# An attention and feed-forward block on eight cores: transpositions in two halves, GpSimd's split sums, earlier projection loads

## The chip, the cores and the metric

The program runs on the 8 cores of one Trainium2 chip. Each core takes one of four batch rows together with one neighbour: the pair shares the row's 4096 tokens, each core writes 2048 of them, and nothing is exchanged between cores. The metric is device time in microseconds of the slowest core.

## The reference, cut to what matters

```python
# x: [4, 4096, 4096] f32; 32 heads of 128
xn  = layernorm(x)
q, k, v = split(xn @ w_attn.T)          # w_attn [12288, 4096], rope on q and k
y   = softmax(causal(q k^T / sqrt(128))) v
y  += gating * softmax(q ak^T / 64) av            # 10 adapter keys and values a head
att = y @ w_proj.T
ffn = xn @ W.T + b + lora(xn)           # rank 8, 16, 32 or 64 chosen by a router (top 1)
out = x + att + ffn
```

## The kernel before, in words

**Stage 1 (normalise, transpose, project).** A core works on 32 tiles of 128 tokens. Its whole order is written out by hand in `stage_order` (lines from 179): a list ORDER of steps that every engine walks, each doing its own part of a step. ("x", T) is a load of tile T on SyncE's queue (L633); ("ln", T) is VectorE's normalisation: eight statistics (L968), an aggregate, a scalar add, a reciprocal and the scaling into the one staging buffer `xstg` (L983); ("sq", T) is ScalarE's square root in the middle of it (L1102); ("tr", T) is 32 transpositions on TensorE in four groups of eight (L740) into two PSUM buffers `tp`, with ScalarE copying each group into `xT` (L1111). The third group waits until the first is copied, the fourth until the second. ("mm", v, o, B) is 32 matmuls for 128 outputs o over the block B of four tiles (L762); VectorE applies the rotary embedding in four operations (L994 to L1001), and SyncE stores the result (L654). ("vv", ...) is the same for values (L772), copied and stored by ScalarE. ("ad", ...) and ("av", ...) are the adapter's keys and values (L783, L791). Weights come on GpSimd's queue into six slots of `wb` (L523), six PSUM banks are used in turn.

After the first eight tiles, a tile's normalisation and transposition are placed by `norms(n, first, span)` ahead of `single(...)`, the one-column-block visit: over a run of visits n = 0, 1, ..., tile first + k is normalised at n = k*span//8 and transposed one visit later. This happens three times: tiles 8 to 15 over 11 visits (span 10), 16 to 23 over 16 (span 15), 24 to 31 over 16 (span 13). Each such visit has two "mm" banks, in the first run an "ad" too. Tiles 12 to 15, 20 to 23 and 28 to 31 all use the single buffer `xd`; the others have two buffers (`xs`, `xh`). The load of the tile that takes a buffer over stands right behind "ln" and "sq" of the one that leaves it.

**Stage 2 (attention, with the feed-forward's matmuls between).** 32 heads, each with four groups of 512 queries and 40 pairs of key tiles (4, 8, 12 and 16 pairs in groups 0 to 3), 1280 pairs n in all. At pair n TensorE computes scores(n) (L884), then `F_COUNT[n]` matmuls of the linear layer (L862; each of the 128 linear banks has 32 and a thirty-third for LoRA, L864, that needs `bt_sb`), then the product with the values for pair n - 3 (L901). ScalarE takes the exponential into one of six `p_sb` (L1167); VectorE masks the diagonal pairs (L1049) and adds the exponentials into `sum_sb` in fp32 (L1056, L1060). The last four pairs of a group are diagonal. For a group's first pair (p = 0) VectorE adds nothing, as p = 1 adds both (group 0 copies a part, L1055). When a group's last pair e is added, GpSimd adds the two halves of `sum_sb` (L554); TensorE multiplies them by a 128x128 matrix of fp32 ones (L913) at the pair that `group_at(n, 4)` gives, ScalarE takes Ln and Exp (L1176, L1180), VectorE scales (L1068) and adds the adapter's part (L1075, TensorE's L921), and SyncE stores to `yT_scr`. `group_at(n, lag)` gives the group whose last pair is n - lag (one later for group 0). The next head's adapter scores and sums stand at pairs 33 and 36, ScalarE's and VectorE's steps for them at 34 to 38. Ahead of the loop TensorE does the first linear bank whole (`linear(33)`). GpSimd's queue loads the linear and projection weights (`load_wo`, L542), SyncE's the keys, queries, values, xf tiles (L584), and stores the linear results to `acc_scr` (L588).

**Stage 3 (projection).** 128 banks of 32 matmuls (L942), in the order of YORDER: eight token tiles for each of eight column blocks, twice. SyncE loads y tiles (`load_y`, L598) and for each bank an x and an acc_scr tile (`load_rest`, L609, L610; three buffers); VectorE adds them and the bias (L1089 to L1095), ScalarE's queue stores the output. TensorE's bank idx waits for VectorE's first add of bank idx - 4. The first `load_rest` waits for all 128 linear stores.

## Time and profile before

| | us |
|---|---|
| timed runs, median of 3 | 8363.97 |
| the three | 7768.94, 8363.97, 8557.05 |
| profiled execution | 7759.8 |
| its span (slowest core, 7) | 7758.2 |
| TensorE matmul busy | 7611.2 (98%) |
| VectorE busy | 3128.8 (40%) |
| ScalarE busy | 1662.1 (21%) |
| GpSimd busy | 301.9 (4%) |
| mean granted clock, core 7 | 0.994 |

The busy times are those of the slowest core's profile. Matmuls overlap one another, so their mean duration is longer than the distance between two of them. Timelines list instructions in order of time, like ones merged: start, length, engine, line, operation, count, and in brackets the idle time before and what ended it. "PE" is TensorE, "DVE" VectorE, "ACT" ScalarE, "POOL" GpSimd, "SPq" SyncE's queue.

### The profile page before, as it was taken

Reading aid. Unit: us, or ns where it says so; the run is one execution under the profiler, and the core shown is the slowest. Engines: PE = TensorE matmul, PEld = TensorE weight load, DVE = VectorE, ACT = ScalarE, POOL = GpSimd, SP = SyncE. Lnnn points to the kernel's source line nnn. Section 1 sums busy time; section 2 is a strip of 40 time slices with the busy share of each in tenths; the row PEclk is TensorE's granted clock in tenths of the full one; section 3 lists DMA queues with packets and bytes.
Section 4 is the critical chain, followed back from the end, with each engine's and each line's share of the span. In section 5 each row is a group of like instructions: output and inputs, shape, how many; then the busy total and the mean of one; then the engine's idle time right before and its main releaser. Section 6 shows DMA issues by size and latency. Waiting matters only on the chain.

```text
span 7758.2 us, 102716 instructions; the slowest of 8 cores (7735.7 to 7758.2 us)
## 1 busy us (share of the span) xinstructions
PE 7611.2 (98%) x37095; PEld 3537.1 (46%) x37095; DVE 3128.8 (40%) x4363; ACT 1662.1 (21%) x2218; POOL 301.9 (4%) x387
## 2 busy tenths in 40 slices
PE   7999999999999999999999999999999999989999
PEld 5544444444444444444444444444444444434444
DVE  6511111113355611111113445777777777722223
ACT  2100000000001100000000002666666666600000
POOL 0000000000000000000000000000000000000000
PEclk9999999999999999999999999999999999999999
DMA  8524222226466624222225446445535554477875
GB/s 212 118 53 95 55 52 50 52 51 119 80 127 152 138 56 113 58 57 51 52 52 111 95 95 156 134 143 153 152 125 153 153 153 131 140 195 200 219 198 161
DMA packets 417869, 904.05 MB, mean 117 GB/s; under 512 B 230560, under 2 KB 280224, under 8 KB 352800
## 3 DMA queue, kind: packets, MB, share of 16 engines
q0 software_dynamic: 36544, 336.86, 24.8%
q1 hardware_dynamic: 226192, 493.32, 19.4%
q10 hardware_dynamic: 154640, 67.30, 2.9%
q8 instruction: 309, 5.06, 0.3%
q14 instruction: 184, 1.51, 0.1%
HBM read 1049.48 MB, written 184.71 MB: 159 GB/s over the span
## 4 chain that ended last, share of the span: by engine, by line
PE 94%; DMA 4%; ACT 1%; issue 1%; DVE 0%; SPq 0%; ACTq 0%; DVEq 0%; POOLq 0%
PE ps L762 34%; PE ps L772 23%; PE f_ps L862 11%; PE pp L942 10%; PE y_ps L901 6%; PE scp L884 6%; PE aux_ps L913 1%; DMA aa<-acc_scr 1%; PE ps L783 1%; PE ps L791 1%; DMA yT_scr<-yosb 1%; ACT xT L1111 1%; DMA xf<-xT_scr 1%; PE f_ps L864 0%; DMA y<-yT_scr 0%
## 5 line engine op out<-in xcount | busy, mean ns | idle before, releaser
L762 PE MATMUL ps<-xT,wb 128*128 128x512 bf16 (+1 forms) x12288 | 2650.6, 378 | 14.1 <-DMA wb<-wqkv 11.6
L762 PEld LDWEIGHTS ps<-xT,wb 128*128 128x128 bf16 x12288 | 1200.6, 98 | 1441.2 <-issue 20.7
L772 PE MATMUL ps<-wb,xT 128*128 128x512 bf16 x8192 | 1770.8, 379 | 0.0
L1167 ACT ACTIVATE psb<-scp 128x1024 bf16<-128x1024 f32 (+3 forms) x1280 | 1130.8, 894 | 649.4 <-PE scp L884 595.8
L772 PEld LDWEIGHTS ps<-wb,xT 128*128 128x128 bf16 x8192 | 800.9, 98 | 968.1 <-issue 3.5
L1060 DVE TENSOR_TENSOR sumsb<-sumsb,psb 128x1024 f32<-128x1024 f32 (+3 forms) x1024 | 1058.8, 1034 | 227.8 <-ACT psb L1167 117.5
L862 PE MATMUL f_ps<-wosb,xf 128*128 128x512 bf16 x4096 | 1067.6, 379 | 8.9 <-DMA xf<-xT_scr 5.3
L942 PE MATMUL pp<-wosb,y 128*128 128x512 bf16 x4096 | 889.1, 380 | 27.0 <-DMA y<-yT_scr 20.1
L994 DVE TENSOR_TENSOR t2f<-ps,srtT_sb 64x512 f32<-64x512 f32 x384 | 266.1, 693 | 1432.6 <-PE ps L762 1392.0
L901 PE MATMUL y_ps<-psb,vsb 128*128 128x512 bf16 (+3 forms) x2560 | 682.2, 349 | 6.3 <-DVE psb L1049 6.2
L884 PE MATMUL scp<-qsb,ksb 128*128 128x512 bf16 (+3 forms) x2560 | 682.6, 349 | 4.8 <-ACT psb L1167 4.5
L942 PEld LDWEIGHTS pp<-wosb,y 128*128 128x128 bf16 x4096 | 401.6, 98 | 514.3 <-issue 34.4
L1129 ACT CAST stv<-ps 128x512 bf16<-128x512 f32 x256 | 150.1, 586 | 2118.0 <-PE ps L772 2118.0
L862 PEld LDWEIGHTS f_ps<-wosb,xf 128*128 128x128 bf16 x4096 | 394.6, 98 | 438.2 <-issue 23.0
L884 PEld LDWEIGHTS scp<-qsb,ksb 128*128 128x128 bf16 x2560 | 245.9, 98 | 288.4 <-issue 89.0
L901 PEld LDWEIGHTS y_ps<-psb,vsb 128*128 128x128 bf16 x2560 | 239.8, 98 | 301.2 <-issue 38.3
L1089 DVE TENSOR_TENSOR obsb<-pp,aa 128x512 f32<-128x512 f32 x128 | 88.5, 691 | 642.6 <-PE pp L942 402.9
L523 POOL DMA_DIRECT2D wb<-wqkv x224 | 121.8, 548 | 4531.6 <-PE ps L762 1940.0
L998 DVE TENSOR_TENSOR ps<-ps,cosT_sb 128x512 f32<-128x512 f32 x384 | 268.7, 700 | 40.9 <-DVE t2f L995 0.9
L1001 DVE TENSOR_TENSOR stk<-ps,t2f 128x512 bf16<-128x512 f32 x384 | 265.7, 692 | 41.8 <-DVE ps L998 2.3
L995 DVE TENSOR_TENSOR t2f<-ps,srtT_sb 64x512 f32<-64x512 f32 x384 | 262.9, 685 | 11.9
L554 POOL TENSOR_TENSOR sumsb<-sumsb 128x512 f32<-128x512 f32 x128 | 163.2, 1275 | 1842.8 <-DVE sumsb L1060 1842.8
(84 smaller groups left out, 2221.1 us busy)
## 6 DMA issues: line engine op xcount, KB each, us to landing
wb<-wqkv POOLq DMA_DIRECT2D x224, 1024.0 KB, 10.3
xf<-xT_scr SPq DMA_DIRECT2D x128, 1024.0 KB, 6.3
wosb<-wp POOLq DMA_DIRECT2D x16, 4096.0 KB, 26.1
xs<-xp SPq DMA_DIRECT2D x16, 2048.0 KB, 20.7
k_scr<-stk SPq DMA_DIRECT2D x256, 128.0 KB, 6.6
v_scr<-stv ACTq DMA_DIRECT2D x256, 128.0 KB
wosb<-wf POOLq DMA_DIRECT2D x8, 4096.0 KB, 30.9
ksb<-k_scr SPq DMA_DIRECT2D x32, 1024.0 KB, 7.2
```

The costliest lines, as they stand in the source:

```text
L762: last = q.matmul(ps[u % 6][:, t0 * 128:512], wb[:, slot, cc * 128:(cc + 1) * 128], xT[B % 4][:, t0:4, cc, :], start=(cc == 0), stop=(cc = ...
L772: last = q.matmul(ps[u % 6][:], xT[T // 4 % 4][:, T % 4, cc, :], wb[:, 0:4, cc * 128:(cc + 1) * 128], start=(cc == 0), stop=(cc == NC - 1))
L862: q.matmul(f_ps[:], xf[k % 3][:, cc, :], wo_sb[og % 2][:, cc, :], start=(cc == 0), stop=False)
L884: last = q.matmul(scp[n % 2][:, b, 0:N], k_sb[par][:, tiles[b] * 128:(tiles[b] + 1) * 128], q_sb[par][:, g * 512 + c0:(g + 1) * 512], star ...
L901: last = q.matmul(y_ps[hg % 2][:, c0:512], v_sb[par][:, tiles[b], :], p_sb[i % 6][:, b, 0:N], start=(p == 0 and b == 0), stop=(p == 4 * g ...
L942: last = q.matmul(pp[idx % 4][:], y3[y_slot(tb)][:, cc, :], wo_sb[w % 2][:, cc, :], start=(cc == 0), stop=(cc == NC - 1))
L994: q.tensor_mul(t2[0:64, :], p[64:128, :], srtT[64:128, c0:c0 + 512]).then_inc(s_dve, 1)
L995: q.tensor_mul(t2[64:128, :], p[0:64, :], srtT[0:64, c0:c0 + 512]).then_inc(s_dve, 1)
L998: q.tensor_mul(p[:], p[:], cosT[:, c0:c0 + 512]).then_inc(s_dve, 1)
L1001: q.tensor_add(stk[n % 3][:], p[:], t2[:]).then_inc(s_evd, 1)
L1060: q.tensor_add(sum_sb[hg % 2][:, :, c0:512], sum_sb[hg % 2][:, :, c0:512], p_sb[n % 6][:, :, 0:N]).then_inc(s_sum, 1)
L1167: q.activation(p_sb[n % 6][:, :, 0:N], scp[n % 2][:, :, 0:N], AF.Exp, bias=EXPB, scale=S128).then_inc(s_ex, 1)
```

## The change

It has four parts. (1) The step "tr" becomes two, ("tr", T, 0) and ("tr", T, 1), of two groups each; `norms` goes into `single`, which puts the first half ahead of the visit's first "mm" bank and the second half behind it; "ln" stays ahead of the first bank, while "sq" and the load "x" move behind it and behind the second half. (2) For groups 0 to 2 GpSimd splits the sum into three bf16 parts (add, copy, subtract, copy, subtract), and TensorE multiplies each by bf16 ones in one accumulation, four pairs later than before (for group 0: `group_at` now adds 4 where it added 1, so three more); the chain from there, ScalarE's and VectorE's steps, moves with it, and the next head's adapter steps go to pairs 36 to 39. Group 3 is left as it was. (3) 32 instead of 33 linear matmuls stand ahead of the loop; the thirty-third follows in the loop, with its copy on ScalarE and its store. (4) SyncE loads y tiles 1 to 3 and the first three x and acc_scr tiles right after the attention loop, ahead of the last two linear stores; each `load_rest` waits only for the linear store of its own tile; the load of weights 9 waits for y tile 3.

```diff
-        def norms(n, first, span):
-
-            order.extend(("tr", first + k) for k in range(8) if k * span // 8 + 1 == n)
-            for k in range(8):
-                if k * span // 8 == n:
-                    ln(first + k, X_NEXT[first + k])
-
-        def single(o, slot, blocks, prefix, normed):
+        def single(o, slot, blocks, prefix, normed, n=None, first=0, span=1):
             v = visit([o], slot, normed)
-            order.extend(("mm", v, o, B) for B in blocks)
+            turned = [first + k for k in range(8) if n is not None and k * span // 8 + 1 == n]
+            begun = [first + k for k in range(8) if n is not None and k * span // 8 == n]
+            order.extend(("tr", T, 0) for T in turned)
+            order.extend(("ln", T) for T in begun)
+            order.append(("mm", v, o, blocks[0]))
+            order.extend(("tr", T, 1) for T in turned)
+            for T in begun:
+                order.extend([("sq", T)] + ([("x", X_NEXT[T])] if X_NEXT[T] is not None else []))
+            order.extend(("mm", v, o, B) for B in blocks[1:])
...
-            e = n - lag - (g == 0)
+            e = n - lag - 4 * (g < 3)
...
-        counts, ends, done, used, rest = [], {-1: 0}, 33, 33 * 512.0, True
+        counts, ends, done, used, rest = [], {}, 32, 32 * 512.0, False
...
                 elif w <= 9:
                     q.wait_ge(s_f, NT3 * (w - 1))
+                    if w == 9:
+                        q.wait_ge(s_y3[y_slot(3)], 16)
...
-                    q.tensor_add(sum_sb[hg % 2][:, 0, :], sum_sb[hg % 2][:, 0, :], sum_sb[hg % 2][:, 1, :]).then_inc(s_fold, 1)
+                    if g == 3:
+                        q.tensor_add(sum_sb[hg % 2][:, 0, :], sum_sb[hg % 2][:, 0, :], sum_sb[hg % 2][:, 1, :]).then_inc(s_fold, 1)
+                    else:
+                        total, rest = sum_sb[hg % 2][:, 0, :], sum_sb[hg % 2][:, 1, :]
+                        if hg >= 1:
+                            q.wait_ge(s_rs, hg)
+                        q.tensor_add(total, total, rest).then_inc(s_part, 1)
+                        q.wait_ge(s_part, n_part + 1)
+                        q.tensor_copy(part_sb[:, 0, :], total).then_inc(s_part, 1)
+                        q.wait_ge(s_part, n_part + 2)
+                        q.tensor_sub(rest, total, part_sb[:, 0, :]).then_inc(s_part, 1)
+                        q.wait_ge(s_part, n_part + 3)
+                        q.tensor_copy(part_sb[:, 1, :], rest).then_inc(s_part, 1)
+                        q.wait_ge(s_part, n_part + 4)
+                        q.tensor_sub(part_sb[:, 2, :], rest, part_sb[:, 1, :]).then_inc(s_fold, 1)
+                        n_part += 4
...
-                if idx == 0:
-                    for par in range(2):
-                        q.wait_ge(s_fst[par], 16 * (NF // 2))
+                k = og * NT3 + tb
+                q.wait_ge(s_fst[k % 2], 16 * (k // 2 + 1))
...
-            load_y(1)
+            for tb in range(1, 4):
+                load_y(tb)
+            for idx in range(3):
+                load_rest(idx)
             for k in range(F_IN, NF):
                 if k + 3 < NF:
                     load_xf(k + 3)
                 store_lin(k)
-            load_y(2)
-            load_y(3)
-            load_rest(0)
-            load_rest(1)
-            load_rest(2)
...
-            linear(33)
+            linear(32)
...
-                    q.matmul(aux_ps[:], ones_f[:], sum_sb[hg % 2][:, 0, :], start=True, stop=True).then_inc(s_rs, 1)
+                    if hg % 4 == 3:
+                        q.matmul(aux_ps[:], ones_f[:], sum_sb[hg % 2][:, 0, :], start=True, stop=True).then_inc(s_rs, 1)
+                    else:
+                        for i in range(3):
+                            last = q.matmul(aux_ps[:], ones_b[:], part_sb[:, i, :], start=(i == 0), stop=(i == 2))
+                        last.then_inc(s_rs, 1)
```

## Rows read from the trace of the kernel before

**Rows 1.** List of the cores.

```profile
core 7: 7758.2 us, clock 0.994
```

**Rows 2.** The page's chain that ended last, by engine.

```profile
PE 94%; DMA 4%; ACT 1%; issue 1%; DVE 0%; SPq 0%; ACTq 0%; DVEq 0%; POOLq 0%
```

**Rows 3.** TensorE's waits: total us, times, longest.

```profile
PE tp L740 <- ACT xT L1111: 35.2, 61, 1.0
...
PE pp L942 <- DMA y<-yT_scr: 20.1, 1, 20.1
...
PE f_ps L864 <- DMA btsb<-BTm: 9.0, 1, 9.0
...
PE f_ps L862 <- DMA xf<-xT_scr: 5.3, 1, 5.3
```

**Rows 4.** Timeline of TensorE, first run of tiles (8 to 15).

```profile
185.08 1.07 PE L740 MATMUL tp<-idb,xstg 128*128 128x128 bf16 x16
...
188.08 0.61 PE L740 MATMUL tp<-idb,xstg 128*128 128x128 bf16 x8 [0.31 <-ACT xT L1111]
188.52 13.98 PE L762 MATMUL ps<-xT,wb 128*128 128x512 bf16 x64
```

**Rows 5.** Timeline of TensorE, second run of tiles (16 to 23).

```profile
2236.68 1.06 PE L740 MATMUL tp<-idb,xstg 128*128 128x128 bf16 x16
...
2239.90 13.98 PE L762 MATMUL ps<-xT,wb 128*128 128x512 bf16 x64
```

**Rows 6.** Timeline of SyncE's queue, the loads of tiles 13 and 14.

```profile
253.04 0.33 SPq L633 DMA_DIRECT2D xd<-xp  x1
256.08 4.38 SPq L654 DMA_DIRECT2D k_scr<-stk  x2
271.40 0.33 SPq L633 DMA_DIRECT2D xd<-xp  x1
```

**Rows 7.** Timeline of VectorE, the statistics of tile 13.

```profile
262.54 4.85 DVE L968 BATCH_NORM_STATS2 stats<-xd 128x6 f32<-128x512 f32 x8 [2.46 <-DMA xd<-xp]
```

**Rows 8.** Timeline of TensorE, tile 30.

```profile
2658.35 1.87 PE L740 MATMUL tp<-idb,xstg 128*128 128x128 bf16 x16 [2.87 <-DVE xstg L983]
```

**Rows 9.** Timeline of TensorE in attention, a group's sum with ones.

```profile
5411.74 1.02 PE L913 MATMUL aux_ps<-sumsb,ones_f 128*128 128x512 f32 x2
5412.60 0.59 PE L884 MATMUL scp<-qsb,ksb 128*128 128x512 bf16 x2
```

**Rows 10.** Timeline of GpSimd, one group's add.

```profile
4892.05 1.26 POOL L554 TENSOR_TENSOR sumsb<-sumsb 128x512 f32<-128x512 f32 x1 [24.21 <-DVE sumsb L1060]
```

**Rows 11.** The attention loop: from:to, length, busy (x instructions) by engine, clock, DMA.

```profile
4763.00:6802.00 2039.00, 2022.50 (x9700) 939.41 (x9698) 1526.17 (x2007) 1360.48 (x1746) 165.71 (x134) 1.00 0.48 145
```

**Rows 12.** Timeline of VectorE around that add.

```profile
4891.02 0.28 DVE L1049 TENSOR_TENSOR psb<-psb,mksb 128x256 bf16<-128x256 bf16 x1
...
4892.18 1.27 DVE L1049 TENSOR_TENSOR psb<-psb,mksb 128x256 bf16<-128x256 bf16 x1 [0.28 <-ACT psb L1167]
```

**Rows 13.** VectorE's waits for other engines, 600 us of attention (5100 to 5700).

```profile
DVE sumsb L1060 <- ACT psb L1167: 35.7, 66, 1.9
DVE sumsb L1056 <- ACT psb L1167: 34.0, 29, 2.2
DVE ynsb L1068 <- ACT rirsb L1180: 29.8, 11, 3.8
...
DVE psb L1049 <- ACT psb L1167: 7.7, 14, 1.8
```

**Rows 14.** The chain that ended last, in order of time: start, length.

```profile
4752.55 40.47 DMA xf<-xT_scr
...
6838.35 32.52 DMA y<-yT_scr
```

**Rows 15.** Timeline of SyncE's queue after the attention loop.

```profile
6822.40 0.45 SPq L598 DMA_DIRECT2D y<-yT_scr  x1
```

**Rows 16.** Timeline of VectorE in the projection, bank 3.

```profile
6898.19 0.69 DVE L1089 TENSOR_TENSOR obsb<-pp,aa 128x512 f32<-128x512 f32 x1 [14.84 <-DMA aa<-acc_scr]
```

More of the change, by code:

```diff
@@ L88, in _ @@
             q.memset(ones_f[:], 1.0)
+            q.memset(ones_b[:], 1.0)
     es1 = ExitStack()
@@ L237, in stage_order @@
         early("mm", 1, 0)
-        order += [("tr", 4), ("sq", 5), ("ln", 7), ("x", 9)]
+        order += [("tr", 4, 0), ("tr", 4, 1), ("sq", 5), ("ln", 7), ("x", 9)]
         early("mm", 2, 0)
-        order += [("tr", 5), ("sq", 6)]
+        order += [("tr", 5, 0), ("tr", 5, 1), ("sq", 6)]
         early("mm", 3, 0)
-        order += [("tr", 6), ("sq", 7)]
+        order += [("tr", 6, 0), ("tr", 6, 1), ("sq", 7)]
         early("mm", 4, 0)
@@ L245, in stage_order @@
             early("mh", k, 1)
-        order.append(("tr", 7))
+        order += [("tr", 7, 0), ("tr", 7, 1)]
         for k in range(5):
@@ L252, in stage_order @@
         for n, o in enumerate(EARLY[5:]):
-            norms(n, 8, 10)
-            single(o, n % 3, (0, 1), True, 0)
+            single(o, n % 3, (0, 1), True, 0, n, 8, 10)
         for half in range(2):
@@ L258, in stage_order @@
                 for n, o in enumerate(EARLY):
-                    if n >= 1:
-                        norms(n - 1, 24, 13)
                     if n == 3:
                         order.append(("tab", 3))
-                    single(o, n % 3, (4, 5), False, 0)
+                    single(o, n % 3, (4, 5), False, 0, n - 1, 24, 13)
             for n in range(8):
@@ L283, in stage_order @@
             for n, o in enumerate(EARLY):
-                if half == 0:
-                    norms(n, 16, 15)
                 if half == 1 and n == 13:
@@ L289, in stage_order @@
                     order.append(("akt",))
-                single(o, n % 3 if half == 0 else n % 6, (b + 2, b + 3), False, 64 * (half + 1))
+                single(o, n % 3 if half == 0 else n % 6, (b + 2, b + 3), False, 64 * (half + 1),
+                       n if half == 0 else None, 16, 15)
             if half == 0:
@@ L404, in build_program @@
     s_fold = sem("sums_folded")
+    s_part = sem("sums_split")
     s_rs = sem("sums_pe")
@@ L544, in _ @@
             load_wo(1)
-            w_next = 2
+            w_next, n_part = 2, 0
             for n in range(NSL):
@@ L734, in _ @@
                     q.wait_ge(s_ln, T + 1)
-                    for j in range(4):
+                    for j in range(2 * e[2], 2 * e[2] + 2):
                         n = 4 * T + j
@@ L1078, in _ @@
                     adapter_fill(h)
-                h = next_head_at(n, 38)
+                h = next_head_at(n, 39)
                 if h is not None:
@@ L1104, in _ @@
                     T = e[1]
-                    if T >= 16 and T % 4 == 0:
+                    if T >= 16 and T % 4 == 0 and e[2] == 0:
                         q.wait_ge(s_u, LAST_OF_BLOCK[T // 4 - 4])
                         q.wait_ge(s_xTs, 16 * 8)
-                    for j in range(4):
+                    for j in range(2 * e[2], 2 * e[2] + 2):
                         n = 4 * T + j
```

19 lines of the change are left out of this document (10 added, 9 removed).

## The prediction

> **What bounds the kernel now.** The first view is the list of cores: all eight end within 0.3% of one another, so one core's trace stands for the chip [rows 1]. The page's chain of waits is 94% TensorE [rows 2]; the reader is to see that time is won only where TensorE has less to do or waits less. The list of TensorE's waits then gives what can be won without removing work: 35.2 us behind ScalarE's copies of transposed tiles, 20.1 for the projection's input, 9.0 for the LoRA weights and 5.3 for an xf tile [rows 3]. The timelines of the single places, and VectorE's own waits inside the attention stage, price the rest.
>
> All sums start from the profiled execution, 7759.8 us with a span of 7758.2. The three timed runs before lie at 7768.94, 8363.97 and 8557.05; the profiled one is 0.1% under the lowest and 7.2% under the median. I forecast a run of the profiled kind and say nothing of what lifts the other two.
>
> **Transpositions in two halves.** A tile is turned in four groups of eight transpositions, but there are two PSUM buffers, so groups three and four wait for ScalarE's copies of one and two. In the first stretch (tiles 8 to 15) the tile costs 188.52 - 185.08 = 3.44 us [rows 4]; in the later two 3.22 [rows 5]. Without waits a group takes 0.44 (188.08 to 188.52), four take 1.77. With a projection's bank (32 matmuls, 13.98/64 x 32 = 7.0 us) between the halves, the copies are hidden. That saves 1.67 us for 8 tiles and 1.45 for 16: 36.6 us. The eight earliest tiles keep their halves together and gain nothing.
>
> The halving moves two things. The square root now stands on ScalarE behind the copies of the second half; VectorE's normalisation of the next tile waits for that half anyway (the staging buffer is one), and still ends some 4 us before its own transposition, so this costs nothing. The load of the next x tile is worse: on SyncE's queue it stood ahead of the store of the block's first bank and now stands behind it, and that store waits for VectorE's four operations after the normalisation. The rows have the load at 253.04 and the store at 256.08 [rows 6]; the load will come 3.4 us later (3.04 and the store's own 0.33). Most tiles have a second buffer or a free block to cover it. The tiles in xd (12 to 15, 20 to 23, 28 to 31) share one buffer. There the cycle is now load 9.5 (253.04 to the first statistics at 262.54 [rows 7]) and normalisation 8.9 (to the next load at 271.40), 18.4 us against a TensorE step of 19.2 (64 matmuls of 13.9, an adapter bank of 1.9, the 3.44 of a tile [rows 4]). It becomes 18.4 + 3.4 = 21.8 against 17.6. Tile 13 has room; tile 14 would be ready at 296.5 where its transposition is due at 293.7, tile 15 at 318.2 against 314.1: 6.9 us of new waits. In the last stretch tile 30 already waits 2.87 us [rows 8]; its load comes 3.4 later and TensorE 1.45 earlier, so 4.9 us more. After that wait the sixteen transpositions took 1.87 us instead of 1.06 [rows 5, 8], the granted clock being at its lower level; I add 2 us for three such restarts. Together +14 us, with ends 0 (another load in the way is as fast) and +26 (each of six xd tiles late by 4.4). Net of this part: -22.6, range -36.6 to -10.
>
> **Sums on bf16 parts.** The fp32 matmul with ones takes 5412.60 - 5411.74 = 0.86 us [rows 9]; three bf16 ones take 3 x 0.217 = 0.65. For 96 of the 128 groups this saves 0.21 x 96 = 20.5 us, all on TensorE's path. The price is on GpSimd: one add becomes add, copy, subtract, copy, subtract, 384 more instructions, each waiting for the one before. An add takes 1.26 [rows 10]. No row has a GpSimd copy; it has one input where the add has two, so I bound it by 0.3 (VectorE's 0.28 for half the elements is the fastest elementwise row there is) and 1.26, and take 0.65, half of the add. By the Trainium skill's GPSIMD Engine Reference, section "Performance versus the Vector engine", a good one-input loop needs about 0.77 us for 512 elements; by that figure, an estimate, the two copies would add 0.24 to a group. The chain is then 3 x 1.26 + 2 x 0.65 + 5 x 0.1 = 5.6 us, and the sum's matmul is moved four pairs later (three in group 0), 4 x 1.59 (2039 us over 1280 pairs [rows 11]) = 6.4 us. With four of VectorE's sums let in between its steps it is 5.6 + 4 x 1.1 = 10.0 us. From the scores of a group's last pair to the end of the moved matmul's pair there are nearly nine pairs, 14 us, less some 3 for exponential, mask and add: 11 us, so TensorE just doesn't wait.
>
> GpSimd and VectorE do not run freely side by side. GpSimd's add runs from 4892.05 to 4893.31 [rows 10]; VectorE's mask operation, started at 4892.18, lasts 1.27 instead of 0.28 and ends just behind it [rows 12]. So a VectorE operation with both inputs in SBUF waits out a GpSimd one, and the sums and masks are of that kind. The Trainium skill says so as a rule (SBUF — State Buffer, section "Who interferes with whom"): whoever issues first has the shared pair for the whole instruction; the trace agrees. Price: an operation of VectorE that is met loses at most 1.26, and about 0.9 where its own start-up is hidden in the wait. VectorE waits for other engines 35.7 + 34.0 + 29.8 + 7.7 = 107.2 us in 600 [rows 13], 11.4 us in a head of 63.7 (2039/32). A chain that blocks it for c us costs 3c a head. All five blocked at full length: c = 6.3, 18.9 a head, too much. None: 0. I take 2.3: after a group's last pair comes a pair for which VectorE adds nothing (p = 0), and the first two or three GpSimd operations fall in it; the last two or three each meet a sum. 3 x 2.3 = 6.9 is under 11.4, and buffers (six of psb, three pairs to the mask's deadline) carry a lag of 2 us. I allow 3 us of new waits over the stage. Net: -17.5.
>
> The adapter's steps, moved by three pairs, keep their distances and are costed at nothing; what hides them is TensorE's linear matmuls, and lost cover would cost 0.4 us a head.
>
> **The start of attention.** The thirty-third linear matmul moves behind eight pairs, so the 9.0 us wait for the LoRA weights goes. What is late next is the xf tile of the third linear bank: issued at 4752.55, landed 40.47 later [rows 14], and TensorE already waits 5.3 us for it [rows 3]. Its landing is set by the loads around it, which don't move; TensorE merely arrives some 9 us sooner. Same work lies before that wait, so I take 0, with ends -12 (9.0 and the slow clock after it) and +3.
>
> **The projection's loads.** y tiles 2 and 3 are issued at 6838.35, after the last linear stores, land 32.5 us later [rows 14] beside a 4 MB weight load, and TensorE waits 20.1 us. Now tiles 1 to 3 are issued together at 6822.4, where tile 1 already was [rows 15], and the weight load waits for the third. Three tiles (3 MB) and 1.75 MB behind them, at the 6 MB in 32.5 us that the old pair had with the weights, take 26 us: landed by 6848, due at 6851. So the 20.1 us and some 2.7 us of slow clock go. What is late next: the other five y tiles, weights 9 and the fourth aa tile. Five MB of y and 4 of weights are moved from about 6840 at the same rate, ending near 6889; then the fourth aa tile, which VectorE already awaited for 14.84 us [rows 16], and for which the eighth bank stops, due at 6885. I put 10 to 11 us back: net -12, ends 0 and -23.
>
> **Sum.** 7759.8 - 22.6 - 17.5 + 0 - 12 = 7707.7; I say 7708, 0.67% less.
>
> **Rivals.**
> First, VectorE becomes the bound through GpSimd's longer hold (slower than before). Place: every head. VectorE needs 63.7 - 11.4 + 3c against a TensorE head of 63.1; from c = 3.6 it decides, and from c = 4.2 it has eaten the other parts' 34.6 us (1.1 a head over the old 63.7). At c = 4.5 the head is 65.8, 2.1 x 32 = 67 more, 7793; at 6.3 it is 71.2, +240, and 7759.8 - 34.6 + 240 = 7965. For it: the blocking [rows 10, 12] and the unpriced copies. Against: the empty pair after each group, and 11.4 us of room.
> Second, the waits only move: the late x loads and the crowd of projection loads give back nearly all. Transpositions -10, projection 0, sums -17.5: 7732. For it: xd's cycle of 21.8 over 17.6.
> Third, the covers hold: the start gives 9, the projection 22.8, sums 20.5, transpositions 22.6: 7685. For it: cores where the xf wait is absent; against: the slowest core has it.
>
> **How the numbers follow.** Forecast 0.60 (own range 7690 to 7735), first rival 0.14, second 0.17, third 0.09. The range 7675 to 7800 holds the second and third whole and the first up to c = 4.5; about 0.12 lies outside. A measurement of this kernel tells about 2% (155 us) from no change. Faster by that would need 155 us where all parts at their best give 92: 0.02. Slower by that needs c above 5.7: 0.05. Within: 0.93.
>
> **What would show it.** Right: TensorE's 35.2 us behind ScalarE's copies falls to some 3; the line of ones has 96 x 3 bf16 matmuls 0.217 apart; 20.1 and 9.0 us are gone from its waits; new waits of some 4 us for VectorE's normalisation stand at tiles 14, 15 and 30; the xf wait has grown to about 15 us; VectorE's waits on ScalarE in attention fall from 107 toward 65 us in 600, and TensorE's waits there stay under 5. Wrong: TensorE waits for the folded or split sums or for masks in every head; GpSimd's copies take over 1.3 us; the tail still waits over 15 us.

## The result, and the profile after

The changed kernel's timed runs that count lie at 7727.67, 7729.01 and 7731.58 us, those of the kernel before beside them at 7765.48 to 7768.94. The ratio is 0.9952, with a 95% interval of 0.9934 to 0.9970: faster by half a per cent and clear of the spread of these runs, but far inside the 2% that tell. The profiled execution took 7727.67 where 7759.8 stood before, 32.1 us less; the forecast was 7708, 52 less. In many runs of this program the cores of one die are held at a lower clock for a while; from such a run only the cores of the other die are used below.

The list of cores: within one execution half of the cores end some 30 us later than the rest.

```profile
core 2: 7726.1 us, clock 0.995
core 3: 7691.6 us, clock 0.996
```

Rows 1's core 7 was also one of its execution's late cores, so late cores are compared with late cores. TensorE's waits, in the same columns as [rows 3]:

```profile
PE tp L759 <- DVE xstg L1007: 53.0, 6, 23.8
PE f_ps L881 <- DMA xf<-xT_scr: 14.5, 2, 10.8
PE pp L966 <- DMA y<-yT_scr: 13.7, 1, 13.7
...
PE pp L966 <- DVE obsb L1113: 8.4, 1, 8.4
PE tp L759 <- ACT xT L1135: 7.6, 14, 1.0
```

The wait behind ScalarE's copies fell from 35.2 to 7.6. All of the 7.6 stands at the eight earliest tiles, which keep their halves together; at the 24 others nothing is left. What rose is the top line: the wait for VectorE's normalised tile, 32.0 in three pieces before (24.3 of it at the very first tile), is 53.0 in six (23.8 at the first tile).

Where the time went, from the starts of matmuls (the scores' and the projection's first; pair k's scores are records 2k + 1 and 2k + 2 of their line):

| stretch, late core | before (core 7) | after (core 2) | difference |
|---|---|---|---|
| start to first scores | 4759.4 | 4737.0 | -22.4 |
| head 0 (pairs 0 to 39) | 67.1 | 77.8 | +10.7 |
| heads 1 to 30 | 1913.4 | 1899.3 | -14.1 |
| head 31, to its last scores | 61.9 | 61.3 | -0.6 |
| to the projection's first matmul | 35.1 | 35.1 | 0 |
| projection, first to last matmul | 915.8 | 910.2 | -5.6 |
| total | | | -32.0 |

The scores' line shows where the heads begin and end (min/median/max ns, first and last start), first of before, then of after:

```profile
L884 PE MATMUL scp<-qsb,ksb x2560: 219/379/634, 4759.4 to 6801.9; 128*128 128x512 bf16 x137, 128*128 128x128 bf16 x20, 128*128 128x256 bf16 x20, 128*128 128x384 bf16 x20
```

```profile
L903 PE MATMUL scp<-qsb,ksb x2560: 216/379/524, 4737.0 to 6775.3; 128*128 128x512 bf16 x137, 128*128 128x128 bf16 x20, 128*128 128x256 bf16 x20, 128*128 128x384 bf16 x20
```

Of the first row's 22.4 us, 9.6 lie between the first linear matmul and the first scores (17.0 before, 7.5 after): the wait for the LoRA weights, which now comes in the loop and is down from 9.0 to 0.5. The first linear matmul itself starts at 4729.5 instead of 4742.4, so stage 1 gave 12.8.

**Stage 1.** The timeline of TensorE in the first run of tiles, where [rows 4] had one piece of 3.44 us a tile:

```profile
182.64 1.07 PE L759 MATMUL tp<-idb,xstg 128*128 128x128 bf16 x16
183.54 7.07 PE L781 MATMUL ps<-xT,wb 128*128 128x512 bf16 x32
190.45 1.06 PE L759 MATMUL tp<-idb,xstg 128*128 128x128 bf16 x16
...
271.74 1.05 PE L759 MATMUL tp<-idb,xstg 128*128 128x128 bf16 x16 [2.88 <-DVE xstg L1007]
...
298.15 1.86 PE L759 MATMUL tp<-idb,xstg 128*128 128x128 bf16 x16 [8.76 <-DVE xstg L1007]
```

A half costs 183.54 - 182.64 = 0.90 us without any wait, as forecast. But at tiles 13, 14 and 15 three waits, 2.88, 8.76 and 2.35 (the third at 319.72), take back 14.0, where 6.9 was forecast; in the third run tile 30 waits 10.35 where it waited 2.87 [rows 8]. SyncE's queue and VectorE show why, beside [rows 6, 7]:

```profile
249.13 0.39 SPq L654 DMA_DIRECT2D xd<-xp  x1
...
275.01 0.39 SPq L654 DMA_DIRECT2D xd<-xp  x1
```

```profile
262.69 4.84 DVE L992 BATCH_NORM_STATS2 stats<-xd 128x6 f32<-128x512 f32 x8 [9.98 <-DMA xd<-xp]
289.10 4.84 DVE L992 BATCH_NORM_STATS2 stats<-xd 128x6 f32<-128x512 f32 x8 [11.46 <-DMA xd<-xp]
```

From issue to first statistics the load of an xd tile takes 13.56 and 14.09 us, where it took 9.5. That it is issued late was in the sum; that it lasts 4 us longer was not.

What the duration goes with can be read in the kernel before, on the same core. Three of its xd loads, in the second run of tiles, have a 1 MB weight load issued 1.9 to 2.4 us behind them on GpSimd's queue, and land after 12.7 to 13.3 us; those of the first run, with the weight load 6.1 to 7.9 us behind, land after 9.1 to 9.4. One of the three:

```profile
L633 SPq DMA_DIRECT2D xd<-xp x1: 333/333/333, 2344.7 to 2344.7; - x1
...
DMA to landing us min/median/max: 13.3/13.3/13.3
```

```profile
2346.95 0.53 POOL L523 DMA_DIRECT2D wb<-wqkv  x1 [13.28 <-PE ps L762]
```

The store that now stands right ahead of the load on SyncE's queue is not what makes it slow: tile 15's load, issued 0.41 us behind such a store at 301.42, with no weight load near, lands after 9.1 us.

**Attention.** One of GpSimd's chains whole, and the first copy of the next group's:

```profile
5110.14 1.26 POOL L567 TENSOR_TENSOR sumsb<-sumsb 128x512 f32<-128x512 f32 x1 [12.60 <-DVE sumsb L1084]
5111.54 1.42 POOL L569 CAST partsb<-sumsb 128x512 bf16<-128x512 f32 x1
5113.11 1.95 POOL L571 TENSOR_TENSOR sumsb<-sumsb,partsb 128x512 f32<-128x512 f32 x1
5115.18 1.42 POOL L573 CAST partsb<-sumsb 128x512 bf16<-128x512 f32 x1
5116.75 2.08 POOL L575 TENSOR_TENSOR partsb<-sumsb,partsb 128x512 bf16<-128x512 f32 x1
...
5141.20 0.61 POOL L569 CAST partsb<-sumsb 128x512 bf16<-128x512 f32 x1
```

A copy takes 0.61 or 1.42, and a subtraction 1.16 (at 5141.96 in the next chain) or 1.95: where VectorE is adding, an operation costs GpSimd 0.8 us more. The chain above, a third group's, lasts 5118.83 - 5110.14 = 8.69 us and ends 0.33 before the sum's matmuls:

```profile
5119.16 0.81 PE L936 MATMUL aux_ps<-partsb,ones_b 128*128 128x512 bf16 x3
5119.81 0.59 PE L903 MATMUL scp<-qsb,ksb 128*128 128x512 bf16 x2
```

The three take 5119.81 - 5119.16 = 0.65, as forecast, and over the whole stage TensorE waits 1.6 us in four pieces for them. VectorE's waits in 5100 to 5700, beside [rows 13]:

```profile
DVE ynsb L1092 <- ACT rirsb L1203: 45.1, 17, 4.0
...
DVE sumsb L1080 <- ACT psb L1190: 13.6, 26, 1.6
DVE pa2sb L981 <- ACT riasb L1172: 7.6, 8, 1.3
DVE psb L1073 <- ACT psb L1190: 4.0, 9, 0.7
```

They sum to 70.3 (107.2 before), and VectorE's busy time in that window is 487.96 where it was 451.98: 36 us more in 9.4 heads, 3.8 a head, 1.3 a group. The forecast had allowed 2.3 for the lock, that is for VectorE and GpSimd holding each other up.

**Start and projection.** The chain that ended last holds the two transfers of [rows 14] again:

```profile
4738.71 41.99 DMA xf<-xT_scr
6811.81 39.89 DMA y<-yT_scr
```

The wait for y is now for tile 4, the first behind the last linear stores, at the projection's fifth bank. With the addends' 8.4 TensorE waits 22.1 us in the projection, where it waited 20.1 + 6.9 = 27.0.

### The profile page after: what moved, and what is told of

It is laid out like the page before. It is cut to its first block, busy times and chain, and to the rows that moved or that the text cites. A ratio compares the mean times of both kernels' runs of the same rounds, so it can differ in the third digit from the quotient of the medians.

```text
span 7726.1 us, 103931 instructions; the slowest of 8 cores (7688.3 to 7726.1 us)
## 1 busy us (share of the span) xinstructions
PE 7586.8 (98%) x37191; PEld 3524.4 (46%) x37191; DVE 3239.9 (42%) x4364; ACT 1659.3 (21%) x2218; POOL 832.2 (11%) x771
## 4 chain that ended last, share of the span: by engine, by line
PE 93%; DMA 3%; DVE 1%; issue 1%; ACT 1%; POOL 0%; SPq 0%; ACTq 0%; DVEq 0%; POOLq 0%
PE ps L781 33%; PE ps L791 23%; PE f_ps L881 11%; PE pp L966 10%; PE y_ps L920 6%; PE scp L903 5%; DMA aa<-acc_scr 1%; PE aux_ps L936 1%; PE ps L810 1%; DMA xd<-xp 1%; PE ps L802 1%; DMA xf<-xT_scr 1%; PE tp L759 1%; DMA y<-yT_scr 1%; PE f_ps L883 0%
## 5 line engine op out<-in xcount | busy, mean ns | idle before, releaser
L781 PEld LDWEIGHTS ps<-xT,wb 128*128 128x128 bf16 x12288 | 1199.5, 98 | 1436.8 <-issue 22.4
L1084 DVE TENSOR_TENSOR sumsb<-sumsb,psb 128x1024 f32<-128x1024 f32 (+3 forms) x1024 | 1138.6, 1112 | 126.1 <-DVE psb L1073 80.4
L881 PE MATMUL f_ps<-wosb,xf 128*128 128x512 bf16 x4096 | 1069.3, 380 | 19.1 <-DMA xf<-xT_scr 14.5
L966 PE MATMUL pp<-wosb,y 128*128 128x512 bf16 x4096 | 888.5, 380 | 22.0 <-DMA y<-yT_scr 13.7
L567 POOL TENSOR_TENSOR sumsb<-sumsb 128x512 f32<-128x512 f32 x96 | 121.5, 1266 | 798.3 <-DVE sumsb L1084 717.8
```

What stands on the lines that cost most here:

```text
L781: last = q.matmul(ps[u % 6][:, t0 * 128:512], wb[:, slot, cc * 128:(cc + 1) * 128], xT[B % 4][:, t0:4, cc, :], start=(cc == 0), stop=(cc = ...
L881: q.matmul(f_ps[:], xf[k % 3][:, cc, :], wo_sb[og % 2][:, cc, :], start=(cc == 0), stop=False)
L966: last = q.matmul(pp[idx % 4][:], y3[y_slot(tb)][:, cc, :], wo_sb[w % 2][:, cc, :], start=(cc == 0), stop=(cc == NC - 1))
L1084: q.tensor_add(sum_sb[hg % 2][:, :, c0:512], sum_sb[hg % 2][:, :, c0:512], p_sb[n % 6][:, :, 0:N]).then_inc(s_sum, 1)
```

## The experiments

Experiments 1 to 4, 5 to 8, and 9 and 10 ran on three chips, with the kernel before beside them. Its best execution was 7769.63 us on the second chip and 7763.27 on the third, so a difference of a few us between experiments on two chips says little.

**1. The x load's place.**

```diff
+            order.extend(("x", X_NEXT[T]) for T in begun if X_NEXT[T] is not None)
             order.append(("mm", v, o, blocks[0]))
             order.extend(("tr", T, 1) for T in turned)
-            for T in begun:
-                order.extend([("sq", T)] + ([("x", X_NEXT[T])] if X_NEXT[T] is not None else []))
+            order.extend(("sq", T) for T in begun)
```

> The changed kernel with the next x tile's load put back ahead of the visit's first bank (ahead of its store on SyncE's queue); the square root stays behind the second half. If the waits of 2.9, 8.8, 2.4 and 10.4 us for the normalisation of tiles 13 to 15 and 30 come from the load's place, the first three go (under 1 us each), the last shrinks to 4 to 5 (2.9 before, and TensorE is 1.4 there sooner), and the span falls by 18 to 22 us, to about 7706. If they come from the square root standing behind the copies, or from the single staging buffer, they stay and the span is that of the changed kernel, 7726 within 5.

Core 6 of it, a late one:

```profile
PE tp L759 <- DVE xstg L1007: 35.1, 5, 23.4
```

```profile
245.14 0.33 SPq L654 DMA_DIRECT2D xd<-xp  x1
```

```profile
254.56 4.85 DVE L992 BATCH_NORM_STATS2 stats<-xd 128x6 f32<-128x512 f32 x8 [2.40 <-DMA xd<-xp]
```

The load takes 254.56 - 245.14 = 9.42 again, the weight load being 6.1 us behind it (251.27), the three waits of the first run are gone, tile 30 waits 3.83, and the first scores start at 4719.5 instead of 4737.0. So stage 1 gives 12.8 + 17.5 = 30.3 us of the 36.6 of the halves, and the load's place had cost 17.5 of them. The theory of the load's place holds; the square root and the staging buffer, left as they were, are not the cause. The late cores' spans are 7700.7 and 7706.2 against 7718.2 to 7726.1.

**2. The y tile that came late.** The loads of y tiles 4 and 5 are put ahead of the last linear stores.

```diff
-            for tb in range(1, 4):
+            for tb in range(1, 6):
                 load_y(tb)
```

> The changed kernel with y tiles 4 and 5 loaded together with 1 to 3, ahead of the first x and acc_scr tiles and of the last two linear stores. If the 13.7 us wait for y tile 4 comes from its being issued after the last linear store, beside the 4 MB of weights 9, it goes and the span falls by about 10 us, to 7716. If the queues together are at their limit there, the same wait appears 7 to 14 us later, at y tile 6 or 7 or at weights 9, and the span stays at 7726 within 4.

The late cores end at 7716.9 and 7715.7, which is the theory's number, but not for its reason. Their projection takes 904.4 and 905.1 us, against 904.7 to 910.2 (mean 907.1) on four late cores of the changed kernel; more of the difference lies in head 0 (73.1 and 74.1 instead of 74.4 to 78.2), which the edit doesn't touch. On the second of them the wait for y is gone and waits for the addends have grown in its place:

```profile
PE pp L966 <- DVE obsb L1113: 16.1, 4, 8.4
```

(8.4 in one piece before the edit.) Some 2 us for 13.7 removed, on the cores that set the time: putting one of this stretch's loads ahead makes another late.

**3. The chain made longer.** The copy, subtraction, copy and subtraction are done twice on the same data, nine GpSimd operations a group.

```diff
+                        for k in range(2):
+                            q.wait_ge(s_part, n_part + 4 * k + 1)
+                            q.tensor_copy(part_sb[:, 0, :], total).then_inc(s_part, 1)
...
+                        n_part += 8
```

> The changed kernel with the last four of GpSimd's five operations done twice over (same values): 9 operations a group. In 600 us of attention VectorE's waits for others fell from 107 (before) to 73 us, 1.3 us a group for five operations. The forecast's first rival says VectorE becomes the bound: by this price its waits fall to about 45 and TensorE would still not be bound by it. But the chain grows from 6.8 us of operations to 12.3, past the 11 us that it has: TensorE then waits for the split sums (L936's line) 1 to 3 us in each of 96 groups, and the span grows by 100 to 290 us. If neither holds, the span stays within 10 of 7726; if VectorE is the bound, TensorE waits for masks and exponentials, not for the split sums.

Cores 6 and 7 are undisturbed from the first scores on: heads 1 to 30 take 2406.6 and 2406.2 us instead of 1899.3, and core 6 waits thus:

```profile
PE aux_ps L937 <- POOL partsb L576: 389.8, 96, 7.4
```

All 96 groups wait, 4.1 us each; that is 12.2 of the 16.9 us that a head has grown by, and the granted clock of 0.93 in this stage (1.00 in the changed kernel's) goes with the rest. TensorE waits for the chain itself. The first rival's mechanism, VectorE falling behind through the lock, doesn't appear: from 5300 to 5900 VectorE's waits for ScalarE sum to 143.2 us, twice the 70.3 of the changed kernel in its 600. The expectation had them fall to 45. It missed that the slower TensorE leaves VectorE more room, so this run shows that the chain becomes the bound first, and not what nine operations would do to VectorE by themselves.

**4. The later places alone.** The places as in the changed kernel, but GpSimd only adds and TensorE does one fp32 matmul, as before.

```diff
-                    if g == 3:
+                    if g <= 3:
                         q.tensor_add(sum_sb[hg % 2][:, 0, :], ...
...
-                    if hg % 4 == 3:
+                    if hg >= 0:
                         q.matmul(aux_ps[:], ones_f[:], ...
```

> The changed kernel with its later places kept, but GpSimd only adds in every group and TensorE multiplies the fp32 sum by fp32 ones (0.86 us), as before. The attention loop shrank by 15 us in the changed kernel where 96 x 0.21 = 20.5 were to be had. If the other 5 us are lost to VectorE being held up by GpSimd, this kernel's loop is 15 us longer than the changed one's and its waits for exponentials return from 9.8 to about 5 us. If they are lost to the later places of the steps, it is 20 us longer and those waits stay. Span 7741 against 7746.

The late cores end at 7738.2 and 7743.8. The mean of heads 5 to 30, on cores without a stall in them, is 63.75 us (cores 5 and 6), against 63.49 before (cores 3 and 6; 63.50 to 63.70 on the others) and 63.25 after (all eight): the later places cost 0.26 a head, and the bf16 parts then give 0.50, of the 0.65 that the matmuls themselves save. So the sums are worth 16 us over 32 heads if the places are taken as given, and 8 net of them. Of the two theories' signs each has one: heads 1 to 30 are 15.0 us longer than in the changed kernel (the first's number), and TensorE's waits for exponentials stay, 9.5 against 9.8 (the second's). Both causes are there. The stall of head 4, below, is gone here too, so it didn't go with the bf16 parts; whether the later places or another part of the change took it was not tried.

**5. The second and third xf tile ahead of head 1's loads.**

```diff
+            load_xf(1)
+            load_xf(2)
             load_head(1)
             load_av(1)
-            load_xf(1)
-            load_xf(2)
```

> Edit: the second and third tile of the linear (xf) are loaded ahead of head 1's q, k, v and adapter values; all else as in the changed kernel. My theory: TensorE's two waits for xf after the first scores (10.77 and 3.70 us in the changed kernel, 5.3 in the kernel before) are there because SyncE puts xf behind head 1's loads, which nothing wants for another 60 us. Then they fall from 14.5 to under 3, head 0 of the late cores from 77.8 to 65 to 68 us, the late cores' spans by 8 to 12 us (7719 to about 7709). Rival 1, the traffic: the loads of xf, the adapter and the weights share the queues at this moment and the sum of bytes sets the end: then the wait turns up again under other names (wb, btsb, head 1's q or k) and the span falls by under 3 us. Rival 2: it falls on the late cores, and the early cores, which have head 0 at 61 us, get nothing, so that both classes end together.

Times of 7727.21 to 7732.66, ratio 0.9947 (0.9929 to 0.9965): no different from the changed kernel's 0.9952. Yet the wait that it was aimed at is gone from every core, and head 0 of the slowest (core 3) takes 65.6 instead of 77.8. Its heads 1 to 30 take 1916.8 instead of 1899.3. Of these 17.5 us, 6.1 are one head, 29, at 69.4 instead of 63.3; the rest lies in smaller stalls. Neither theory had said that. SyncE's queue there, first in this kernel, then in the changed one at the same pairs:

```profile
6596.33 11.18 SPq L606 DMA_DIRECT2D xf<-xT_scr  x1
6607.60 4.44 SPq L610 DMA_DIRECT2D acc_scr<-fasb  x1
```

```profile
6596.62 8.34 SPq L606 DMA_DIRECT2D xf<-xT_scr  x1
6605.06 2.63 SPq L610 DMA_DIRECT2D acc_scr<-fasb  x1
```

```profile
6616.53 3.57 PE L881 MATMUL f_ps<-wosb,xf 128*128 128x512 bf16 x8 [3.06 <-ACT fasb L1178]
```

Behind a head's keys, queries and values the issue of one more load is held for 8 to 11 us; 3 us more of it and a linear's store is late, ScalarE can't reuse the buffer, and TensorE stops for 3.06 us and runs on at a lower granted clock (0.78 in the 10 us that hold the stop, 0.88 in the next 10). The kernel before has a stall of the same family in head 4 (70.8 us against 63.5), which is 7 of the 14.1 us that the heads gained. Here it is a store that takes long: issued at 5029.44, it lands 27.36 us later, VectorE waits 7.72 us for its buffer, and the mask that TensorE needs comes late. The held issue at 5038.87 stands behind that store and falls into the same crowd of loads:

```profile
5029.44 0.37 SPq L689 DMA_DIRECT2D yT_scr<-yosb  x1
...
5038.87 13.46 SPq L584 DMA_DIRECT2D xf<-xT_scr  x1
```

```profile
5056.90 0.69 DVE L1075 TENSOR_TENSOR yosb<-ynsb,aux_ps 128x512 bf16<-128x512 f32 x1 [7.72 <-DMA yT_scr<-yosb]
```

```profile
5060.40 1.01 PE L901 MATMUL y_ps<-psb,vsb 128*128 128x512 bf16 x2 [5.34 <-DVE psb L1049]
```

**6. The old places with the new sums.** Every step is put back to the pair that it has in the kernel before; the split stays.

```diff
-            e = n - lag - 4 * (g < 3)
+            e = n - lag - (g == 0)
...
-                h = next_head_at(n, 36)
+                h = next_head_at(n, 33)
```

> Edit: the sums are split on GpSimd in bf16 parts as in the changed kernel, but every step around them stands at the place that the kernel before gives it (sum, inverse, adapter value and store 3 to 4 pairs earlier, the adapter's scores, exponential and inverse 2 to 3 pairs earlier). My theory: the split's chain of five dependent operations took 6.8 to 8.7 us from VectorE's last addition, of which the kernel before needs only the first 1.3, and its later places leave 5.0 to 5.5 us of slack for the first group and the two next have 5.0 and 0; taken back by 4.9 to 6.5 us, TensorE waits 0 to 1.5 us for two groups of a head and 6 to 7 for the third: 6 to 9 us in each head, some 200 to 290 us in all, TensorE's waits named after partsb, the execution at 7930 to 8020. Rival, what the places cost by themselves: with fp32 sums kept at the later places a head took 63.75 us against 63.49; if the split's chain were covered at the early places too, taking them back would give a head 62.8 to 63.0 us and the execution about 7715.

8077.01 us in the one run made, slower than either theory gave. Core 6:

```profile
PE aux_ps L936 <- POOL partsb L575: 260.6, 69, 7.1
```

```profile
5517.38 1.01 PE L936 MATMUL aux_ps<-partsb,ones_b 128*128 128x512 bf16 x2 [4.55 <-POOL partsb L575]
5518.61 1.06 PE L903 MATMUL scp<-qsb,ksb 128*128 128x512 bf16 x2 [0.22 <-issue]
```

The waits are the 6 to 9 us a head of the theory (260.6 / 32 = 8.1), but heads 1 to 30 take 2226.0 instead of 1899.3, 10.9 more each. The waits, most of them 2.4 to 5 us, are followed by slow matmuls: two scores that take 0.59 at full clock take 1.06 behind the wait shown, the granted clock is 0.50 from 5517 to 5520 and 1.00 again from 5523, and 0.95 over the stage. By these numbers a wait on TensorE costs a third more than its length here. The later places are what the split can't do without; at 0.26 a head they are cheap.

**7. The projection's loads thinned.** y 4 and 5 behind the first three sets of addends and ahead of the stores, y 8 only after the 21st set.

```diff
+            for tb in range(4, 6):
+                load_y(tb)
             for k in range(F_IN, NF):
...
-            for tb in range(4, 9):
+            for tb in range(6, 8):
                 load_y(tb)
...
+                if idx == 20:
+                    load_y(8)
```

> Edit in the projection's loads alone: y tiles 4 and 5 are loaded ahead of the last three linear stores but behind the first three sets of addends, tiles 6 and 7 behind the stores, and tile 8, which the 65th bank is the first to read, only after the 21st set of addends. My theory: what was late in the projection is not one tile but everything queued in the 12 us after the last linear store (y tiles 4 to 8, 2.5 MB, beside two weight loads); with 0.5 MB taken out of it and y 4 and 5 ahead, TensorE's waits there, 13.7 for y and 8.4 for the addends in the changed kernel (0 and 16.1 with y 4 and 5 merely ahead), fall to under 6 together, the projection from 910 to 900 us on a late core, the span by 8 to 12 us. Rival: the whole traffic of that stretch is the bound, the waits move to the weights (wosb) or to y tiles 6 and 7, and the span falls by 2 to 4 us, as with y 4 and 5 ahead.

The slowest core of an undisturbed die is at 7715.9 to 7744.5 in six executions, with a median of 7724.6; in the changed kernel at 7719.2 to 7730.0 in eight, median 7725.2. The projection takes 905.0 and 911.0 on the two late cores of die 0 (904.7 to 910.2 in the changed kernel) and 893.3 and 895.0 on the early ones (900 to 902). So the early cores gain 6 us or so and the late ones, which set the time, nothing that can be told: the theory's 10 is not there, and even the rival's 2 to 4 isn't shown. On core 3 the wait for y is 11.8 and that for the addends 8.6; tile 8 was not what made the others late. (A y tile is 1 MB, so tiles 4 to 8 are 5 MB; the expectation took them for 2.5.)

**8. Three moves together** (1, 5 and 7).

> All three moves of loads together: x loads ahead of the first block's matmuls, xf ahead of head 1's loads, y 4 and 5 ahead and 8 late; no instruction is added or taken out. If the three places are independent, as I hold, the spans of the late cores fall by the sum, 13 + 10 + 8 = about 31 us (7726 to 7695, ratio to the kernel before 0.991 instead of 0.995), with stage 1's waits for x statistics at 35 instead of 52 us. Rival: the end of stage 1 and the start of the attention are one chain, in which the x loads' gain was already partly given back; then the sum is 20 us or less and the xf wait stays above 5 us.

7701.03 to 7706.49 in five runs, ratio 0.9914 (0.9897 to 0.9931): some 66 us less than the kernel before, and by the two ratios some 30 less than the changed one (0.9952 - 0.9914 = 0.0038 of 7768; the two intervals just don't meet, and the two kernels were not timed side by side). That is most of the theory's 31 and more than the rival's 20. What is left on core 3, the slowest:

```profile
PE pp L970 <- DMA y<-yT_scr: 9.7, 1, 9.7
PE pp L970 <- DVE obsb L1117: 9.0, 1, 9.0
PE f_ps L885 <- ACT fasb L1182: 8.0, 14, 3.3
```

The xf wait is gone, but heads 1 to 30 take 1911.5, with head 29 at 68.4.

**9. Two moves** (1 and 7, xf back behind head 1's loads).

> As the kernel with three moves (7701 to 7705 us), but xf 1 and 2 stay behind head 1's loads. With xf ahead alone, head 0 of the late cores lost 12 us (77.8 to 65.6) and the attention's 30 middle heads gained up to 17 (1899.3 to 1916.8), so that the whole stood still. Theory, that the gain is given back: the late cores' pause in head 0 keeps their heads' loads 26 us behind the early cores' ones; without it the loads of all cores fall together, SyncE's queue is held for 11.2 us instead of 8.3 at a head's loads, and a linear's store comes late. Then with two moves the waits for xf are back (10 to 15 us), the middle heads fall to 1899 to 1902 on all cores and the time is that of three moves within 3 us, 7699 to 7707. Rival: the two are unconnected and the middle heads' stalls come by chance from one execution or chip to the next; then two moves cost the 10 us again, 7710 to 7716.

7710.07, 7720.41 and 7724.02, ratio 0.9928 (0.9905 to 0.9951). Heads 1 to 30 take 1899.2 to 1900.0 on all eight cores, head 0 of the late ones 74.8 to 77.1, as the theory had it. But it isn't the whole story: in experiment 7, on experiment 5's chip and without the xf move, the undisturbed cores' heads 1 to 30 take 1904.4 to 1908.4, and core 3's xf load at the same place is held 11.21 us (6595.00). So the xf move adds to the stalls and is not their only source. The time itself came out at the rival's and above. A reason that has nothing to do with either is in the first stage: cores 0, 1, 4 and 5 lose some 25 us in the first 250 us of the program (the 601st matmul of L785, the projections' line, starts at 250.4 on core 0 and at 224.5 on core 2), at a lower granted clock. The windows from 150 to 170, first core 0, then core 3:

```profile
150.00:170.00 20.00, 20.00 (x119) 10.10 (x117) 11.04 (x20) 0.71 (x3) 0.00 (x0) 0.81 0.45 112
```

```profile
150.00:170.00 20.00, 20.00 (x129) 10.36 (x128) 17.55 (x28) 2.38 (x4) 1.56 (x3) 1.00 0.76 250
```

The late cores without it (2 and 7) end at 7692.5 and 7695.7. The kernel before, too, had executions of 7779.88 to 7792.69 beside 7763.27 to 7770.52 on this chip, so such a jump need not be the edit's doing; it was not tried. If the two cores without it are taken, 7692 to 7696 against 7763 before on that chip, two moves are about as good as three; by the timed runs that is not shown.

**10. Three moves, and each linear's store ahead of the xf load.**

```diff
+                    store_lin(k)
                     if k + 3 < NF:
                         load_xf(k + 3)
-                    store_lin(k)
```

> As the kernel with three moves (7701 to 7705 us), but in the attention each linear's store is issued ahead of the load of the next xf but two, not behind it. Theory: in head 29 of the late cores TensorE waits 3.1 to 3.3 us, and the head takes 68.4 instead of 63.3, because ScalarE can't copy a linear into a buffer whose store stood behind an xf load that was held 11.2 us in SyncE's queue (6596.33) and was then held 4.4 us itself. With the store ahead, the stall of head 29 falls under 1.5 us, the 30 middle heads of a late core from 1904 to 1911 to 1900 to 1905, and the time by 4 to 7, to about 7697. Rival: what holds the queue holds whichever instruction comes next, here the store itself; the stall stays within 1.5 us and the time within 3 us of 7701 to 7705. Slower than 7708 if xf then comes late.

7693.91, 7694.24, 7695.94 and 7718.17; ratio 0.9909 (0.9889 to 0.9929), the same as three moves. Core 1 has head 29 at 69.3 still:

```profile
6562.82 9.78 SPq L610 DMA_DIRECT2D acc_scr<-fasb  x1
6572.69 3.88 SPq L606 DMA_DIRECT2D xf<-xT_scr  x1
```

```profile
6581.73 3.57 PE L885 MATMUL f_ps<-wosb,xf 128*128 128x512 bf16 x8 [2.95 <-DMA xf<-xT_scr]
```

The rival holds in its mechanism: whichever instruction comes next is held, here the store for 9.78, and now xf comes late by the 2.95 us that the buffer did before.

## Why the prediction came out as it did

The time was forecast at 7708 and came at 7727.67 from the same kind of run, inside the range and inside the likeliest case's own. The sign was right, the size was 32 of 52 us, and the second rival's 7732, that the waits only move, lies nearer. The total is also helped by one thing that no term named, the stall of head 4. In us against the kernel before, on the late cores:

| term | forecast | measured |
|---|---|---|
| transpositions | -22.6 | -12.8 |
| sums | -17.5 | -8 |
| head 4's stall | 0 | -7 |
| start of attention | 0 | +1 |
| projection | -12 | -5.6 |

**Transpositions: the saving right, the load's term mis-sized.** A half costs 0.90, so the 36.6 are there. The load's term was put at +14 and measured 36.6 - 12.8 = 23.8. Experiment 1 gives the load's place 17.5 of them; part of the rest are tiles that TensorE now reaches sooner (in experiment 1 2.61 us of waits are left at 2270.01 and 3.83 at tile 30, against 2.87 at tile 30 before). The waits came where they were forecast, at tiles 14, 15 and 30, and at tile 13 besides. What failed is the cycle of 21.8 us: it moves the load by 3.4 us and leaves its duration at 9.5. The new issue time, 249.13, lies 2.7 us ahead of a 1 MB weight load on GpSimd's queue (251.82), where the old one, 253.04, had stood between two (243.38 and 259.18), and the load took 13.56. The trace that the forecast was made from held this price, as xd loads with a weight load 1.9 to 2.4 us behind them took 12.7 to 13.3 us there. That two such durations go together is what the traces show; the weight load was not moved by itself. The forecast that the copies' wait falls to some 3 overlooked the eight earliest tiles, whose 7.6 it left alone.

**Sums: measured about -8 net.** The matmuls save 0.21 in each of a head's first two groups and 0.08 in the third. GpSimd's chain takes 5.3 to 8.8 us, where 5.6 was worked out without hindrance and 10.0 with it, and in the third group the sum's matmul starts 0.44 us (median) after the chain's end. "TensorE just doesn't wait" holds, with 1.6 us in all, but that group has no margin, and this is where 0.13 of the missing 0.15 a head lies. What was costed at nothing and wasn't is the later places: 0.26 a head, 8 us (experiment 4). The step that failed is "costed at nothing". In the mean of each pair over heads 5 to 30, 0.12 us of it is at the three pairs after a head's start, where ScalarE's steps for the adapter now fall; where the rest lies stays open.

**The lock.** The first rival needed 3.6 us of VectorE's time per group; 1.3 was measured. The forecast had looked at VectorE's side only. GpSimd's operations are stretched too, by 0.8 us (0.61 to 1.42, 1.16 to 1.95), when VectorE got in first, so that a copy passed the 1.3 us that the forecast had named as a sign of being wrong. By the Trainium skill (SBUF — State Buffer, section "Who interferes with whom") whoever issues first blocks the other for the whole instruction; the trace agrees, in both directions. The Trainium skill's GPSIMD Engine Reference, section "Performance versus the Vector engine", gives about 0.77 us for 512 elements in the best case, from which the forecast had an estimate; the unhindered copy took 0.61, and the measurement decides.

**The unforeseen seven.** Head 4's stall in the kernel before was visible as 70.8 us and was not looked for, as no single wait of the list stood for it. That it went is luck as far as the forecast goes: it makes the heads' total, -14.1, look like the forecast -17.5. Two misses, -9 and +7, cancelled there.

**Attention's start: 0, measured about +1.** The LoRA wait gave 9.6, the xf waits went from 5.3 to 14.5 and their restarts took the rest, as forecast. Experiment 5 adds that removing the xf wait brought nothing at the end of the program, since other stalls came later.

**Projection: -12, measured -5.6.** The 20.1 us wait went. Late next is y tile 4, named in the forecast only among others, not the fourth aa tile: it was issued at 6811.81, behind the last linear stores, landed 39.89 later, and cost 13.7. The forecast had taken 6 MB in 32.5 us for the rate of that stretch and moved 9 MB at it. Its own sign of being wrong, a tail that still waits over 15 us, is met: 13.7 and 8.4 are 22.1. The second rival was nearer here, as in stage 1.

## What to carry to other kernels

A DMA's duration belongs to its place: before moving a load by a few microseconds, look at what the other queues issue in the same stretch, and look for loads of the same kind that already stand in such a place. Keep a load with a single buffer ahead of what can wait. A removed wait may come back as other stalls; judge it by the end of the program and by a table of every loop turn, not by the wait's own line. When work goes to an idle engine, count the latency of its dependent chain and the distance to the consumer first; GpSimd was busy for 205 of 600 us here, and the distance cost 0.26 us a head where lacking it cost 10.9.

## What the hardware showed that had not been expected

- An issue on SyncE's queue can itself take 8 to 13 us (11.18, 9.78, 13.46) behind 2.5 MB of a head's loads and more on GpSimd's queue, and everything behind it is late by that. With the core's DMA engines at a share of 1.0 it moved as little as 161 GB/s (core 3, 6590 to 6600, experiment 5), and 355 thirty microseconds later. That the other cores' loads take the difference fits the heads' phases (the end of head 0 is spread over 29 us between the cores in the changed kernel, over 14 in experiment 5; the issue is held 8.3 and 11.2 us) and experiment 9; it was not shown by stopping another core's loads.
- After 8.76 us without work TensorE's sixteen transpositions took 1.86 us, after 2.88 us they took 1.05. In experiment 6 some two waits a head, most of 2.4 to 5 us, brought the stage's granted clock to 0.95 and a third on top of their own length.
- A granted clock of 0.81 to 0.83 of full speed in each window of 20 us from 130 to 230 us, on four of eight cores of one execution (experiment 9), goes with 25 us lost, more than most of the edits are worth; TensorE was busy throughout these windows. What sets it off stays open.
- A 2 MB load lands after 9.1 to 9.4 us, or after 12.7 to 13.3 when a 1 MB weight load is issued 1.9 to 2.4 us behind it on another queue (kernel before, core 7).
- VectorE's copy of 128x10 bf16 elements took 1.13 us beside GpSimd's chain (at 5117.73, until the subtraction's end at 5118.83) and 0.17 before: even ten elements wait until the GpSimd operation is done.
